# Last edge block of a graph network kernel: Z accumulated chunk by chunk in four banks, and the first node's row work reordered

### Which function is being tuned?

```python
xn = layernorm(x)
h = mish(concat(xn[src], xn[dst], edge_attr) @ W1 + b1)
messages = mish(h @ W2 + b2)                       # 5000 x 512
agg = segment_sum(messages, dst)                   # 10000 x 512
u = mish(concat(xn, agg) @ W3 + b3)
y = xn + u @ W4 + b4
x = x + layernorm(y) * gamma + beta
y0 = layernorm(x)[0]                               # row 0 starts the ODE
x = x + rk4_rows(y0)                               # row t: state after t steps
```

### What does the change do?

Only what follows the last block's second layer is changed. Z is accumulated chunk by chunk for all four parts at once, in banks 4, 5, 0 and 1, each chunk when its `msgl` is ready. The row products (`row_part`) stand between the messages and the combines. The matrix products of the ODE weights come after the row's column turn. On VectorE and ScalarE the statistics of the first node block, the small matrices and the three low parts of the biases and weights (`parts_low`) move behind the sums; `parts_low` now runs within the first picard step.

```diff
+        LAST = (4, 5, 0, 1)
 ScalarE
-            z_high(NE - 1, 0)
-            act.wait_ge(s["xv_done"], S)
-            (Ln, Exp of the first node block's variance)
-            for q in range(1, S):
-                z_high(NE - 1, q)
-                sums_out(NE - 1, q - 1)
-            sums_out(NE - 1, S - 1)
+            z_high(NE - 1, 0, at=LAST[0])
+            z_high(NE - 1, 1, at=LAST[1])
+            for q in range(2, S):
+                z_high(NE - 1, q, at=LAST[q])
+                sums_out(NE - 1, q - 2, at=LAST[q - 2])
+            for q in range(S - 2, S):
+                sums_out(NE - 1, q, at=LAST[q])
...
+            (Ln, Exp of the first node block's variance, ahead of row_guess(21, 1))
 VectorE
+            z_low(NE - 1, 0, LAST[0])
+            z_low(NE - 1, 1, LAST[1])
+            for q in range(2, S):
+                z_low(NE - 1, q, LAST[q])
+                row0_add(NE - 1, q - 2)
+            for q in range(S - 2, S):
+                row0_add(NE - 1, q)
             row_wait(8)
             nc.vector.tensor_copy(row_cols[:, 1, :], banks[6][:, 8:8 + KD]).then_inc(s["row_steps"], 1)
-            (bn_stats of xraw; z_low, row0_add of each part, with bn_aggr, M_T .. M_one,
-             slope, bias_half, bias_full and refine of the node block between them)
             row_wait(10)
...
             (row_cols 2 .. 6)
+            (o_slope_up, o_mat_up: M_T .. M_one, slope, bias_half, bias_full, y0b3)
+            (x_in: bn_stats, bn_aggr of the first node block)
             (memsets)
-            (rhs_hi 2: steps_rhs low, b3_parts(2) low)
             (y0b3_wide)
+            (pre_ln: refine, shift of the first node block)
             row_wait(18)
             nc.vector.tensor_tensor(row_y[:, :], banks[3][0:1, :], row_norm_b4[:, :], ALU.add)
...
-            dve.wait_ge(s["rhs_hi"], 3)
-            nc.vector.tensor_tensor(b3_parts(4).bitcast(f32r), y0_beta[:, :], b3_parts(3), ALU.subtract)
...
+            def parts_low():
+                (the three subtractions: steps_rhs low, b3_parts(2), b3_parts(4))
...
             for it in range(S):
                 picard(it)
                 x_low(0, it, it + 1)
                 if it == 0:
                     (V_const)
+                    parts_low()
 TensorE, after layer2(NE - 1)
-            (fW3 x fW1T into bank 7, fW1T x fb3 into bank 7)
-            (row products, 16 matmuls into bank 6)
-            pe.wait_ge(s["lo_done"], 2 * KD * NE)
-            for q in range(S):
-                messages(NE - 1, q)
-                if q:
-                    combine(NE - 1, q - 1)
-            combine(NE - 1, S - 1)
+            for k in range(KD):
+                pe.wait_ge(s["lo_done"], 2 * KD * NE - KD + k + 1)
+                for q in range(S):
+                    if k == 0 and q < 2:
+                        pe.wait_ge(s["c_out"], S * (NE - 2) + 3 + q)
+                    elif k == 0:
+                        pe.wait_ge(s["m_done"], 2 * KD * NE - KD + q - 1)
+                    cols = slice(q * P, (q + 1) * P)
+                    for n, (l, r) in enumerate(((msgh, W3h), (msgh, W3l), (msgl, W3h))):
+                        op = nc.tensor.matmul(banks[LAST[q]][0:P, :], l[:, k, cols], r[:, k, :], start=(k == 0 and n == 0),
+                                              stop=(k == KD - 1 and n == 2))
+                    if k == KD - 1:
+                        op.then_inc(s["z_up"], 1)
+            row_part(0)
+            row_part(1)
+            combine(NE - 1, 0, LAST[0])
+            row_part(2)
+            combine(NE - 1, 1, LAST[1])
+            row_part(3)
+            combine(NE - 1, 2, LAST[2])
+            combine(NE - 1, 3, LAST[3])
             pe.wait_ge(s["row0_sum"], S * NE)
             to_columns(b3_bc[96:P + 1, :], ident[96:P + 1, P:P + 1], 2, (s["row_steps"], 9))
+            (fW3 x fW1T into bank 7, fW1T x fb3 into bank 7)
             pe.wait_ge(s["row_steps"], 17)
             pe.wait_ge(s["n_staged1"], 16)
             (row_cols 6 x node_staging 1 into bank 3)
```

More of the change, by code:

```diff
@@ L827, in rows_norm, with z_high @@
                                          scale=e_rstd[:, a:a + 1]).then_inc(s["rows_normed"], 1)
-            def z_high(i, q, first=False):
+            def z_high(i, q, first=False, at=None):
                 act.wait_ge(s["z_up"], S * i + q + 1)
@@ L833, in z_high, with sums_out @@
                     act.wait_ge(s["c_up"], S * i + q - 1)
-                nc.scalar.activation(zh[:, q % 2, :], banks[4 + q % 2][0:P, :], ACT.Copy).then_inc(s["z_hi"], 1)
-            def sums_out(i, q, first=False):
+                bank = banks[4 + q % 2 if at is None else at]
+                nc.scalar.activation(zh[:, q % 2, :], bank[0:P, :], ACT.Copy).then_inc(s["z_hi"], 1)
+            def sums_out(i, q, first=False, at=None):
                 act.wait_ge(s["c_up"], S * i + q + 1)
@@ L840, in sums_out @@
                     act.wait_ge(s["scattered"], 16 * (S * (i - 1) + q + 1))
-                nc.scalar.activation(zsum[0:P + 1, q, :], banks[4 + q % 2][0:P + 1, :], ACT.Copy).then_inc(s["c_out"], 1)
+                bank = banks[4 + q % 2 if at is None else at]
+                nc.scalar.activation(zsum[0:P + 1, q, :], bank[0:P + 1, :], ACT.Copy).then_inc(s["c_out"], 1)
             def exp(n, m, bias=None, first=False):
@@ L963, in _ @@
             layer2(NE - 1, t=False, ahead=False)
-            z_high(NE - 1, 0)
-            act.wait_ge(s["xv_done"], S)
-            nc.scalar.activation(shift[:, :, 0], mv[:, :, 0, 1], ACT.Ln, bias=eps_col[0:P, :]).then_inc(s["pre_ln"], 1)
-            act.wait_ge(s["pre_ln"], 1)
-            nc.scalar.activation(rstd[:, :, 0], shift[:, :, 0], ACT.Exp, scale=-0.5).then_inc(s["pre_ln"], 1)
-            for q in range(1, S):
-                z_high(NE - 1, q)
-                sums_out(NE - 1, q - 1)
-            sums_out(NE - 1, S - 1)
+            z_high(NE - 1, 0, at=LAST[0])
[5 more added lines that the diff above has]
+                sums_out(NE - 1, q, at=LAST[q])
             act.wait_ge(s["row_steps"], 11)
@@ L985, in _ @@
             nc.scalar.activation(b3_parts(1).bitcast(f32r), b3_parts(0), ACT.Copy).then_inc(s["rhs_hi"], 1)
+            act.wait_ge(s["xv_done"], S)
+            nc.scalar.activation(shift[:, :, 0], mv[:, :, 0, 1], ACT.Ln, bias=eps_col[0:P, :]).then_inc(s["pre_ln"], 1)
+            act.wait_ge(s["pre_ln"], 1)
+            nc.scalar.activation(rstd[:, :, 0], shift[:, :, 0], ACT.Exp, scale=-0.5).then_inc(s["pre_ln"], 1)
             row_guess(21, 1)
@@ L1309, in row0_add, with z_low @@
                 nc.vector.tensor_tensor(b3_bc[96:P + 1, :], b3_bc[96:P + 1, :], zsum[96:P + 1, q, :], ALU.add).then_inc(s["row0_sum"], 1)
-            def z_low(i, q):
+            def z_low(i, q, at=None):
                 dve.wait_ge(s["z_hi"], S * i + q + 1)
-                nc.vector.tensor_tensor(zl[:, q % 2, :], banks[4 + q % 2][0:P, :], zh[:, q % 2, :].bitcast(f32),
+                bank = banks[4 + q % 2 if at is None else at]
+                nc.vector.tensor_tensor(zl[:, q % 2, :], bank[0:P, :], zh[:, q % 2, :].bitcast(f32),
                                         ALU.subtract).then_inc(s["z_lo"], 1)
@@ L1398, in _ @@
-            z_low(NE - 1, 0)
-            dve.wait_ge(s["xs_done"], S)
-            for q in range(S):
[L1401 to L1422, removed]
@@ L1423, in _ @@
-            row0_add(NE - 1, 2)
-            row0_add(NE - 1, 3)
             row_wait(10)
@@ L1437, in _ @@
             nc.vector.tensor_tensor(row_cols[:, 6, :], row_cols[:, 6, :], row_cols[:, 5, :], ALU.mult).then_inc(s["row_steps"], 1)
+            dve.wait_ge(s["o_slope_up"], 1)
+            dve.wait_ge(s["o_mat_up"], 1)
+            dve.wait_ge(s["o_set"], O_SET)
+            nc.vector.tensor_copy(M_T[:, :], banks[7][0:H, 0:H]).then_inc(s["o_mats"], 1)
+            for to, scale in ((M_half, DT / 2), (M_full, DT), (M_six, DT / 6), (M_one, 1.0)):
+                nc.vector.scalar_tensor_tensor(to[:, :], banks[7][:, 0:128], scale, blocks[:, :], ALU.mult,
+                                               ALU.mult).then_inc(s["o_mats"], 1)
+            nc.vector.tensor_copy(slope[:, :], banks[7][:, 128:129]).then_inc(s["o_slope"], 1)
+            dve.wait_ge(s["o_slope"], 1)
+            nc.vector.tensor_scalar(bias_half[:, :], slope[:, :], DT / 2, fb1[:, :], ALU.mult, ALU.add).then_inc(s["o_slope"], 1)
+            nc.vector.tensor_scalar(bias_full[:, :], slope[:, :], DT, fb1[:, :], ALU.mult, ALU.add).then_inc(s["o_slope"], 1)
+            nc.vector.tensor_copy(y0b3[:, :, 1], fb3[:, :]).then_inc(s["y0T"], 1)
+            for h in range(2):
+                dve.wait_ge(s[X_IN[0][h]], 32)
+                for q in (2 * h, 2 * h + 1):
+                    nc.vector.bn_stats(stats[:, q, 0, :], xraw[:, 0, q, :]).then_inc(s["xs_done"], 1)
+            dve.wait_ge(s["xs_done"], S)
+            for q in range(S):
+                nc.vector.bn_aggr(mv[:, q, 0, :], stats[:, q, 0, :]).then_inc(s["xv_done"], 1)
```

(42 more changed lines are left out.)

### Where does the old version spend its time?

The page is one execution under the profiler, slowest core; times in us unless marked ns, Lnnn a source line. Parts: engine busy times, 40 slices in busy tenths (PEclk is TensorE's granted clock), DMA queues, the critical chain, the costliest instruction groups (busy, mean ns, idle before and its releaser), DMA issues.

```text
span 1273.4 us, 18873 instructions
## 1 busy us (share of the span) xinstructions
PE 1147.3 (90%) x5343; PEld 914.6 (72%) x5343; DVE 840.0 (66%) x1640; ACT 850.8 (67%) x1376; POOL 641.9 (50%) x743
## 2 busy tenths in 40 slices
PE   0669999999999999997577699999999999999994
PEld 0558888888888888875334378887888878888883
DVE  2556767677676775476337357767877778777854
ACT  0557677687686876763346467878887688877861
POOL 4421424424244151112101247887888887888877
PEclk9779999999999999998578899999999999999997
DMA  6699514334233241244410264655666656566433
GB/s 172 187 332 324 141 29 95 67 63 89 44 77 89 39 91 29 29 110 89 101 29 9 64 163 133 164 139 146 172 163 174 155 135 171 167 176 162 119 107 101
DMA packets 85821, 154.42 MB, mean 121 GB/s; under 512 B 45505, under 2 KB 48775, under 8 KB 78018
## 3 DMA queue, kind: packets, MB, share of 16 engines
q1 hardware_dynamic: 51214, 122.96, 34.7%
q0 software_dynamic: 34560, 30.90, 12.1%
HBM read 100.68 MB, written 52.97 MB: 121 GB/s over the span
## 4 chain that ended last, share of the span: by engine, by line
PE 56%; POOL 11%; issue 8%; DMA 8%; DVE 7%; ACT 7%; SPq 2%; POOLq 0%; DVEq 0%; ACTq 0%
PE bank L1670 22%; PE bank L1712 17%; PE bank L1935 6%; DMA steps_in<-in_time_parts_dram 5%; PE bank L1674 4%; POOL yb L773 3%; POOL xnb L786 2%; POOL rstd L761 2%; SPq L545 1%; PE bank L1888 1%; PE bank L1879 1%; PE bank L1931 1%; POOL ob L778 1%; DMA rows<-in_x_dram,dst_cur 1%; DVE stats L1638 1%
## 5 line engine op out<-in xcount | busy, mean ns | idle before, releaser
L695 POOL DMA_INDIRECT message_sums<-zsum,sum_row_i x36 | 73.6, 2043 | 204.8 <-DMA message_sums<-zsum,sum_row_i 152.5
L1712 PE MATMUL bank<-fTh,W1h 128*128 128x500 f32 x360 | 140.6, 390 | 11.3 <-DVE W1l L1126 11.3
L1670 PE MATMUL bank<-W4h,uTh 128*125 128x512 f32 x320 | 132.3, 413 | 0.0
L1935 PE MATMUL bank<-xTh,W3ah 128*128 128x500 f32 x320 | 131.9, 412 | 0.0
L1670 PE MATMUL bank<-W4h,uTl 128*125 128x512 f32 x320 | 126.4, 395 | 0.0
L1670 PE MATMUL bank<-W4l,uTh 128*125 128x512 f32 x320 | 126.3, 395 | 0.0
L1935 PE MATMUL bank<-xTh,W3al 128*128 128x500 f32 x320 | 126.0, 394 | 0.0
L1935 PE MATMUL bank<-xTl,W3ah 128*128 128x500 f32 x320 | 125.4, 392 | 0.0
L1712 PE MATMUL bank<-fTh,W1l 128*128 128x500 f32 x320 | 125.3, 392 | 0.0
L1712 PE MATMUL bank<-fTl,W1h 128*128 128x500 f32 x320 | 125.1, 391 | 0.0
L786 POOL TENSOR_TENSOR xnb<-xraw,b_bc 125x512 f32<-125x512 f32 x80 | 120.1, 1502 | 0.0
(11 more groups left out here) (283 smaller groups left out, 3332.8 us busy)
## 6 DMA issues: line engine op xcount, KB each, us to landing
message_sums<-b_bc SPq DMA_DIRECT2D x20, 1024.0 KB, 10.2
xraw<-in_x_dram SPq DMA_DIRECT2D x40, 448.0 KB
agg<-message_sums SPq DMA_DIRECT2D x20, 896.0 KB
ob<-in_x_dram SPq DMA_DIRECT2D x20, 896.0 KB
out_dram<-ob SPq DMA_DIRECT2D x20, 896.0 KB
steps_in<-sums_by_time SPq DMA_DIRECT2D x60, 62.5 KB
attr<-in_edge_attr_dram SPq DMA_DIRECT2D x20, 125.0 KB
drow_i<-in_dst_dram SPq DMA_DIRECT2D x10, 244.1 KB
```

Of the source, the lines that this page charges most:

```text
L695: nc.gpsimd.indirect_dma_start(message_sums[:, :], bass.IndirectOffsetOnAxis(ap=(sum_row_last if last else sum_row_i)[:, q:q + 1], axis=0) ...
L1670: op = nc.tensor.matmul(to, l, r, start=(m == 0), stop=(m == len(passes) - 1))
L1712: op = nc.tensor.matmul(banks[m][:, 0:R], l, r, start=(n == 0), stop=(n == len(passes) - 1))
L1935: op = nc.tensor.matmul(banks[m][:, 0:R], l, r, start=False, stop=(n == len(passes) - 1))
```

### What were the times without the change?

| what | value |
|---|---|
| median of 3 runs | 1273.85 us (1271.62 to 1275.23) |
| profiled execution, its own time | 1275.18 us |
| profiled execution, its span | 1273.4 us |
| TensorE matmul busy | 1147.3 us (90%) |
| VectorE busy | 840.0 us (66%) |
| ScalarE busy | 850.8 us (67%) |
| GpSimd busy | 641.9 us (50%) |

### Faster or slower?

The edit hardly moved the run time (-0.26%).

The changed kernel takes 1270.77 us (median of 11 runs) against 1273.86 us before (11 runs): 3.1 us less, a ratio of 0.9974 with a 95% interval of 0.9962 to 0.9986. Faster, then, by about a quarter of a per cent: little, but the interval does not reach 1. One of the 11 runs was in a slow state (1953.84 us at a granted clock of 0.56 of full speed), and the ratio is that of the others. The changed kernel's profiled execution took 1272.81 us with a span of 1271.0 us; TensorE's busy time (1148.8 us) and VectorE's (838.9 us) are those of before within 1.5 us, as expected of a change that only moves work.

A forecast was written before the change was run, and what follows sets the result against it. The bound was the serial chain from the messages through column turn, row product and row_y to the fixed-point iteration. Gain: 4.6 - 1.0 + 0.2 = 3.8 us, so 1270.0 us, range 1266.5 to 1273.5.

The forecast's parts named there:

- the wait that it named for the column turn: ScalarE's copy of the last part's sums waits for the same part's scatter one block earlier, landing at 592.09 us.
- the column turn 5.6 us earlier: Start of the turn of row 0's sums: 593.7 us instead of 599.31, after copy, addition and small copy (about 1.6 us).
- the row product end 5.3 us earlier: On TensorE behind the column turn: row product expected to end near 603.1 us, ahead of row_y's expected start at 603.8.
- VectorE's chain of small matrices, statistics and refinement: On VectorE from 596.4 us, about 7.4 us: row_y starts at 603.8 instead of 608.40, leaving 4.6 us.
- 1.0 us for the three low parts: On VectorE ahead of the second picard copy, 0.68 us each against 0.42 us of slack; 1.0 us taken off the gain.
- The 0.2 us credited for the subtraction that left the chain: Subtraction leaving the chain to y0; 0.2 us added to the gain.
- The way to slower that it named: First node block's load, issued about 11 us later, holds row_y past 608.40; time about 1275 us, chance of slower 0.07.

### Why the prediction came out right, and which terms were off

The forecast was 1270.0 us with 1266.5 to 1273.5 as its range; the kernel took 1270.77 us, 3.1 us less than before where 3.8 were forecast. The direction held, and so did the wait that it named for the column turn; several terms of the sum had other sizes. That the sum came so near is in part luck: at row_y 1.0 us less was won than forecast (3.6 instead of 4.6), and 0.5 us of that came back because the three subtractions behind it cost half of what was taken off for them.

Four names are used below. The column turn is the matmul that turns the sums of row 0 into a column; the row product is the 512-column product that follows it and gives row_y; the row products are the one-column products that the change put among the combines (a combine sums one part of Z over equal targets); the small products are the two matrix products of the ODE's weights, which stood ahead of the messages and now stand behind the column turn. All of them run on TensorE.

The main cause of the outcome: the gain that was measured comes with Z summed by chunks into four banks, and the moves, as they were made, added nothing to it that the times show (1270.77 us with them, 1270.91 us without). The messages start with the first chunk (1.1 us earlier), and no part waits for a bank any more (1.10 and 0.70 us before). With that alone, and the row products and small matrices left where they were, the kernel took 1270.91 us against 1273.64 us (ratio 0.9975, interval 0.9960 to 0.9990), the same gain as the whole change (0.9974), and the node blocks began 3.1 us earlier against 3.2. Moving the row products and the small products out of the way brought the column turn another 4.3 us forward (20.97 instead of 25.28 us after the second layer), and 3.2 us of that were given back before row_y (11.87 us from the turn instead of 8.63), because the small products had been put between the turn and the row product, where the chain waits for TensorE. With the small products put back ahead of the messages it was 9.78 us from the turn to row_y; with them behind the row product, and their VectorE work in a later wait, 8.73 us. The moves without the four banks were not run, so what they are worth by themselves is not shown.

Step by step:

- The prediction put the column turn 5.6 us earlier, held there by the scatter of the last part one block before. It came 6.4 us earlier. The scatter does hold it: in two runs with the small products moved elsewhere the copy of the last sums waited for this DMA until 590.32 and 590.48 us. But the landing was read as the start of GpSimd's next row, and it comes earlier than that: in the run with the small products behind the row product, the copy starts 8.8 us after the scatter's issue (581.51 to 590.32), while GpSimd's next row starts 9.6 us after it (591.12). That is most of the 0.8 us. In the changed kernel's own trace the last combine ended at 589.55 us and the scatter, by estimate from these 8.8 us, at 589.4 us (issued at 580.56), so close together that the profile names TensorE.
- The prediction had the row product end 5.3 us earlier and so left about 3.0 us from the start of the column turn to the start of the row product, which is the column turn and the small products at what they took before (1.05, 1.05 and 0.95 us). That step took 5.3 us (591.24 to 596.51), and this is the term that was mis-sized: the small products took 2.08 and 1.71 us, and the column turn 1.83 us. TensorE's granted clock was 0.52 of full speed from 585.2 to 603 us of the changed kernel's span, the lower level (1.2 GHz) nearly throughout, after the engine had begun the one-column row products; before, the small products (granted 1.00 from 571.9 to 573.6 us) and the column turn (1.00 from 583.6 to 599.3 us, up to its start) ran at the upper level (2.4 GHz). The Trainium skill (TensorE: Matmul & The Clock Gate, Part 1) names the same two levels, set by how busy the engine has been; the trace agrees with the levels, 0.50 from 591.2 to 596.5 us and 1.00 from 582.0 to 585.2 us.
- The prediction said VectorE's chain of small matrices, statistics and refinement would hold row_y, 4.6 us earlier than before. It came 3.6 us earlier, at 603.11 us, when the row product also ended (596.51 + 6.56 = 603.07): both engines had waited for the small products, VectorE until 596.62. The chain itself was shorter than estimated, 6.5 us instead of 7.4. With the products put back ahead of the messages on TensorE, row_y came 2.2 us earlier; with them behind the row product, and their VectorE work in a later wait, 3.2 us earlier, and the kernel took 1266.87 us against 1273.64 us (ratio 0.9944, 0.9925 to 0.9963). Part of both is the clock: the row product took 5.80 and 5.00 us there instead of 6.56, and at 6.56 us the two gains would by estimate be 1.9 and 1.8 us.
- The prediction took off 1.0 us for the three low parts (subtractions of 512 columns), which now stand on VectorE ahead of the second copy of V, the matrix of the fixed-point iteration. Their cost was 0.5 us: the gain was 3.63 us at the last matmul of the first fixed-point step and 3.10 us at the guess, the matmuls behind the iteration. VectorE ran them one behind the other from 622.07 to 624.00 us, and the copy of V behind them; TensorE waited 0.78 us for that copy. It got some of it back in its next wait, which was 0.35 us instead of 0.61, since ScalarE no longer had another copy to finish first. The Trainium skill (PSUM — Partial Sum Buffer, Engine vs sequencer instructions) calls VectorE's queue strictly first in, first out; the rows agree. The 0.2 us credited for the subtraction that left the chain were 0.04.
- The way to slower that it named, the first node block's load landing late, did not happen in the changed kernel: its statistics ran back to back from 598.01 us. It is near: with the small products behind the row product, the third of the four statistics waited 0.19 us for that load.

What stays open: how much of the gain with the chunks and four banks alone is order, and how much is the moment at which the clock changes. The row product took 5.07 us there and 6.35 before, so 1.3 us of its 2.5 us at row_y belong to the clock in that one execution; only 1.2 us were won at the start of the row product. The gain in time is the mean of many executions, and how the clock moved in the others is not on record for this stretch.

### What carries over to other kernels?

Before moving work into a gap, ask what the chain waits for behind it; a gap on TensorE that ends with the chain's own next instruction was a bad place here. The same sixteen matmul instructions cost nothing ahead of the messages (the chain waits for a scatter later on) and about 2 us of row_y behind the column turn, in one execution of each. When moving small matmuls, price them at the clock of their new place: these took 3.8 us instead of 2.0. And look for the wait that stands hidden behind the one you remove: once the banks were free and the row products out of the way, the scatter's landing set the column turn in two of the runs, and came within 0.2 us of it in the changed kernel.

### What did the runs show of the hardware that was not expected?

The moment at which TensorE's clock falls is not fixed by its program alone. The changed kernel and the run in which the small products were moved behind the row product have the same TensorE program up to the column turn. In the first (the changed kernel) the clock fell between the second and the third group of row products, and the last group of row products took 1.70 us; in the second it was still at the upper level there, and the group took 0.95 us. Windows of the changed kernel, ahead of the fall and behind it (busy us and count of each engine, PEclk the granted clock, DMA share, GB/s):

```profile
582.00:585.20 3.20, 3.20 (x29) 3.06 (x27) 0.21 (x1) 0.59 (x2) 0.53 (x1) 1.00 0.27 26
585.20:603.00 17.80, 16.11 (x47) 9.38 (x47) 11.16 (x39) 5.03 (x13) 1.96 (x1) 0.52 0.72 154
```

Windows of the run with the small products behind the row product, ahead of the fall and behind it:

```profile
582.70:587.30 4.60, 4.60 (x38) 4.38 (x38) 1.57 (x3) 1.77 (x4) 0.79 (x1) 1.00 0.28 30
587.30:600.40 13.10, 8.58 (x22) 3.15 (x21) 8.29 (x28) 3.85 (x10) 2.35 (x1) 0.61 0.90 178
```

In the first kernel TensorE counts as busy without a gap from 582 to 589.5 us, with row products of one column among the combines, and the clock fell within that stretch.
